# Column blocks of 152, 512 and 512 in the token stage, with the next tile's narrow block interleaved

### Which function is being tuned?

```python
# layer 1: one adapter for each sequence
base = einsum('bsi,oi->bso', x, weight) + bias
low = einsum('bsi,bri->bsr', x, lora_a[adapter_id])
y = base + scale * einsum('bsr,bor->bso', low, lora_b[adapter_id])
# layer 2: base product, plus two of eight LoRA experts
weights, selected = top_k(einsum('bsd,ed->bse', y, gate_w), 2)
weights = softmax(weights)
w_full = sum(one_hot(selected, 8) * weights[..., None], axis=2)
low = einsum('bsd,erd->ebsr', y, lora_A)
lora = einsum('ebsr,eor,bse->bso', low, lora_B, w_full)
out = x + (einsum('bsd,od->bso', y, base_w) + base_b) + 2.0 * lora
```

### What does the change do?

The blocks of the token stage become 152 columns (ranks and gate only), 512 and 512. Block 0 has no output columns any more, so that the expert products, the final additions and the last stores go by two blocks instead of three. The next tile's block 0 no longer stands as a run of 24 matmuls behind this tile's block 2: each of its matmuls follows one of this tile's block 2. The transpose of the weighted ranks moves to k-tile 5 of this mixed block. In the last tile block 2 stands alone, in the first block 0.

```diff
-OUT0 = 256
-TBLOCKS = [(0, GW - D + OUT0), (GW - D + OUT0, GW - (D - OUT0) // 2), (GW - (D - OUT0) // 2, GW)]
+TBLOCKS = [(0, GW - D), (GW - D, GW - D // 2), (GW - D // 2, GW)]
...
+OUT_BLOCKS = range(1, NB)
+NO = len(OUT_BLOCKS)
...
-                for n in range(NB):
-                    dve.wait_ge(s_out, NB * t + n + 1)
+                for n in OUT_BLOCKS:
+                    dve.wait_ge(s_out, NO * t + n)
                     slot = o_sb[:, h, out_cols(n)]
                     dve.tensor_tensor(slot, out_sums(h, n), slot, ALU.add).then_inc(s_free, 1)
...
-            def first_block(t, h, b, between=()):
+            def first_block(t, h, b):
                 pe.wait_ge(s_xlo, t + 1)
                 pe.wait_ge(s_as, b + 1)
-                block_sums(t, h, 0, between).then_inc(s_first, 1)
+                block_sums(t, h, 0).then_inc(s_first, 1)
+
+            def last_and_next_first(t, h, b_next, between):
+
+                lo2, hi2 = TBLOCKS[2]
+                lo0, hi0 = TBLOCKS[0]
+                pe.wait_ge(s_free, STAGE_A + NO * (t - 2) + 2)
+                pe.wait_ge(s_xlo, t + 2)
+                pe.wait_ge(s_as, b_next + 1)
+                for k in range(KT):
+                    for n, (a, m) in enumerate(PASSES):
+                        wide = pe.matmul(sums(h, 2), x[h][:, a, k, :], g[:, m, k, lo2:hi2], start=(k == 0 and n == 0),
+                                         stop=False, skip_group_check=True)
+                        if k == KT - 1 and n == 2:
+                            wide.then_inc(s_xused, 1)
+                        narrow = pe.matmul(sums(1 - h, 0), x[1 - h][:, a, k, :], g[:, m, k, lo0:hi0],
+                                           start=(k == 0 and n == 0), stop=False, skip_group_check=True)
+                    for after, step in between:
+                        if k == after:
+                            step()
+                narrow.then_inc(s_first, 1)
...
-                block_sums(t, h, 2, between=[(5, transpose_weighted)] if last else ()).then_inc(s_xused, 1)
+                if last:
+                    block_sums(t, h, 2, between=[(5, transpose_weighted)]).then_inc(s_xused, 1)
+                else:
+                    last_and_next_first(t, h, b + (h == TPB - 1), between=[(5, transpose_weighted)])
                 ins = stack_product(h, 2)
                 if h == TPB - 1:
                     ins.then_inc(s_cfree, 1)
-                if not last:
-                    first_block(t + 1, 1 - h, b + (h == TPB - 1), between=[(1, transpose_weighted)])
                 pe.wait_ge(s_lwl, t + 1)
-                for n in range(NB):
+                for n in OUT_BLOCKS:
                     expert_products(h, n)
```

More of the change, by code:

```diff
@@ L178, in out_cols @@
             lo, hi = TBLOCKS[b]
-            return slice(max(lo - R - EG, 0), hi - R - EG)
+            return slice(lo - R - EG, hi - R - EG)
         def ranks_first(ap):
@@ L187, in out_sums @@
         def out_sums(h, b):
-            return sums(h, b)[:, R + EG if b == 0 else 0:]
+            return sums(h, b)
         def split_high(act, out, raw):
@@ L272, in batch @@
                         load_c(lambda part: p_dram[part][bass.ds((b + 1) * R, R), :])
-                    sp.wait_ge(s_free, STAGE_A + NB * t + NB)
+                    sp.wait_ge(s_free, STAGE_A + NO * t + NO)
                     sp.dma_start(out[bass.ds(t, 1)].rearrange("t p w -> (t p) w"), o_sb[:, h, :]).then_inc(s_store[h], 16)
@@ L281, in _ @@
             for t in range(TILES - TPB, TILES):
-                for n in range(NB):
-                    sp.wait_ge(s_free, STAGE_A + NB * t + n + 1)
+                for n in OUT_BLOCKS:
+                    sp.wait_ge(s_free, STAGE_A + NO * t + n)
                     cols = out_cols(n)
@@ L286, in _ @@
             for h in range(2):
-                sp.wait_ge(s_store[h], 16 * (B - 1 + NB))
+                sp.wait_ge(s_store[h], 16 * (B - 1 + NO))
         @block.gpsimd
@@ L672, in block_sums @@
                 lo, hi = TBLOCKS[b]
-                pe.wait_ge(s_free, STAGE_A + NB * (t - 2) + b + 1)
+                if b:
+                    pe.wait_ge(s_free, STAGE_A + NO * (t - 2) + b)
                 for k in range(KT):
@@ L723, in tile @@
                     ins.then_inc(s_cfree, 1)
-                if not last:
-                    first_block(t + 1, 1 - h, b + (h == TPB - 1), between=[(1, transpose_weighted)])
                 pe.wait_ge(s_lwl, t + 1)
-                for n in range(NB):
+                for n in OUT_BLOCKS:
                     expert_products(h, n)
+            pe.wait_ge(s_free, STAGE_A - 2 * NB + 1)
             first_block(0, 0, 0)
```

### What did one profiled run look like?

The page is one execution under the profiler, slowest core; times in us unless marked ns, Lnnn a source line. Parts: engine busy times, 40 slices in busy tenths (PEclk is TensorE's granted clock), DMA queues, the critical chain, the costliest instruction groups (busy, mean ns, idle before and its releaser), DMA issues.

```text
span 366.3 us, 5706 instructions
## 1 busy us (share of the span) xinstructions
PE 357.6 (98%) x2030; PEld 355.8 (97%) x2030; DVE 165.8 (45%) x474; ACT 68.5 (19%) x151; POOL 18.3 (5%) x37
## 2 busy tenths in 40 slices
PE   4999999999999999999999999999999999999996
PEld 4899999999999999999999999999999999999996
DVE  2996956244335334343353433534345334453333
ACT  3755122212314202101011011010110102101010
POOL 1002050000040000000000000000000000000000
PEclk9999999999999999999999999999999999999999
DMA  7761332041013241440423413224143142341311
GB/s 219 260 214 57 84 107 99 1 172 57 0 57 116 48 165 58 139 152 23 182 79 105 171 57 140 98 99 172 57 139 118 54 172 82 115 161 35 116 57 57
DMA packets 15773, 39.31 MB, mean 107 GB/s; under 512 B 2067, under 2 KB 7315, under 8 KB 15764
## 3 DMA queue, kind: packets, MB, share of 16 engines
q1 hardware_dynamic: 15764, 39.20, 30.6%
HBM read 29.39 MB, written 10.10 MB: 108 GB/s over the span
## 4 chain that ended last, share of the span: by engine, by line
PE 96%; DMA 2%; SPq 1%; DVE 1%; ACT 0%; issue 0%
PE ps L676 56%; PE ps L637 24%; PE ps L626 6%; PE ps L698 6%; PE ps L692 2%; DMA wf_raw<-wf 2%; PE ps L716 0%; SPq L211 0%; DVE o_sb L594 0%; PE ps L653 0%; PE ps L707 0%; SPq L206 0%; DVE wf_hl L194 0%; ACT wc_hl L191 0%; DVE wc_hl L194 0%
## 5 line engine op out<-in xcount | busy, mean ns | idle before, releaser
L676 PE MATMUL ps<-g,x 128*128 128x384 f32 (+1 forms) x1152 | 219.7, 343 | 0.0
L676 PEld LDWEIGHTS ps<-g,x 128*128 128x128 f32 x1152 | 204.5, 188 | 1.1
L637 PE MATMUL ps<-wf_hl,wc_hl 128*128 128x388 f32 (+1 forms) x504 | 89.4, 338 | 0.0
L637 PEld LDWEIGHTS ps<-wf_hl,wc_hl 128*128 128x128 f32 x504 | 89.0, 188 | 0.0
L194 DVE TENSOR_TENSOR lw_hl<-ps,lw_hl 128x128 fp32r<-128x128 f32 x16 | 4.7, 291 | 66.0 <-ACT lw_hl L191 66.0
L626 PE MATMUL ps<-wf_hl,wc_hl 128*128 128x388 f32 (+1 forms) x144 | 27.2, 351 | 5.7 <-ACT wf_hl L191 4.9
L626 PEld LDWEIGHTS ps<-wf_hl,wc_hl 128*128 128x128 f32 x144 | 26.5, 197 | 6.0 <-ACT wf_hl L191 4.9
L457 DVE SCALAR_TENSOR_TENSOR bsum<-wf_hl,bc,bsum 128x388 f32<-128x388 f32 (+1 forms) x48 | 27.7, 620 | 0.8 <-DVE bsum L457 0.6
L194 DVE TENSOR_TENSOR g<-ps,g 128x388 fp32r<-128x388 f32 (+3 forms) x24 | 12.8, 556 | 29.6 <-ACT g L191 29.6
L594 DVE TENSOR_TENSOR o_sb<-ps,o_sb 128x384 f32<-128x384 f32 (+1 forms) x48 | 24.1, 513 | 2.2 <-PE ps L698 1.0
L698 PE MATMUL ps<-wc_hl,lw_hl 128*128 128x384 f32 (+1 forms) x144 | 25.0, 318 | 0.0
(11 more groups left out here) (50 smaller groups left out, 133.4 us busy)
## 6 DMA issues: line engine op xcount, KB each, us to landing
x_raw<-xT SPq DMA_DIRECT2D x16, 512.0 KB, 4.4
o_sb<-xr SPq DMA_DIRECT2D x16, 512.0 KB, 3.2
out<-o_sb SPq DMA_DIRECT2D x14, 512.0 KB, 2.7
wf_raw<-wf SPq DMA_DIRECT2D x7, 580.0 KB, 5.6
wc_raw<-wc SPq DMA_DIRECT2D x6, 512.0 KB, 3.2
c_st<-p_dram SPq DMA_DIRECT2D x21, 72.5 KB, 2.2
p_dram<-p_hl SPq DMA_DIRECT2D x2, 580.0 KB, 4.4
wf_raw<-wc SPq DMA_DIRECT2D x8, 128.0 KB, 3.8
```

The costliest lines, as they stand in the source:

```text
L637: ins = pe.matmul(out_block(odd, b), stationary(a, k), wf_moving[b][:, m, k, :], start=(k == 0 and n == 0), stop=(k == KT - 1 and n == 2))
L676: ins = pe.matmul(sums(h, b), x[h][:, a, k, :], g[:, m, k, lo:hi], start=(k == 0 and n == 0), stop=False, skip_group_check=True)
```

### How fast was the old version?

| | before |
|---|---|
| time, median of 3 runs | 368.19 us |
| time of the profiled execution | 368.09 us |
| its span | 366.3 us |
| PE busy | 357.6 us (98%), 2030 matmuls |
| DVE busy | 165.8 us (45%) |
| ACT busy | 68.5 us (19%) |
| granted TensorE clock | 9 of 9 in all 40 slices |

### Did it help?

The edit cost 4.0% of the run time.

| | before | after |
|---|---|---|
| time, median of 4 runs | 368.40 us (368.03 to 368.70) | 383.34 us (382.72 to 383.86) |
| profiled execution | 368.09 us | 383.86 us |
| its span | 366.3 us | 382.1 us |
| PE busy, matmuls | 357.6 us, 2030 | 372.9 us, 1982 |
| PEld busy | 355.8 us (97%) | 332.3 us (87%) |

The change makes the kernel slower: ratio 1.0405, 95% interval 1.0386 to 1.0425. In the two profiled executions the token stage grew by 14.9 us, which is the growth of the median. The other 0.95 us of the span lie in the first stage, whose code the change leaves alone and whose end falls anywhere from 122.23 to 123.62 us in the six profiles of this case. The granted clock is 9 of 9 in all 40 slices, as before.

A forecast was written before the change was run, and what follows sets the result against it. The prediction took TensorE to bound the kernel, by the spacing of its matmuls. +15 us for the matmuls of 152 columns and -0.3 us for fewer expert products led to 383 us, range 375 to 388, slower 0.85.

The forecast's parts named there:

- TensorE bounds the token stage: Token stage: TensorE has 96% of the span in the chain of waits, so only the spacing of its matmuls counts.
- a straight line through the cost of 256 and 384 columns: Token stage blocks: 0.44 ns a column, from 0.119 and 0.175 us, gives 0.232 us for 512 columns, 0.073 for 152.
- a floor set by the next weight load: Matmuls of 152 columns: the next matmul's load must hide under them, so each costs 0.11 to 0.12 us.
- A wide neighbour doesn't lift the floor: Interleaved block: a wide matmul ahead leaves the narrow one's cost, since a load appears to run under one matmul only.
- 24 matmuls in each of 16 tiles, 0.04 us each, make +15 us: Block 0 of the token stage: 384 matmuls of 152 columns, each about 0.04 us above the line, add 15 us.
- Six expert products of 512 columns for nine of 256 and 384 save 0.3 us: Expert products of each tile: six take 1.39 us against 1.41 for nine, -0.3 us in 16 tiles.
- The split of x and the token stack fit before the transpose asks for them: Behind the interleaved block: their chain (1.05 + 1.23 + 0.2 + 0.17 us) still fits, so evictions stay off the path.
- The rival: Transpose between 384-column matmuls: the 0.05 us are its own, no floor; about 367.7 us; faster 0.10, within 0.2% 0.05.

### Why was the prediction right?

**The main cause.** 383.34 us were measured where the kernel before took 368.40. The token stage has as many matmuls and as many streamed columns in its blocks as before, but 24 matmuls of each tile now stream 152 columns, and the 128 weight columns that the next matmul needs take longer to load (0.11 us) than 152 columns to stream (0.07 us). The difference is lost at every one of them. The number that shows it: with the weight columns of 23 of 24 wide matmuls halved (which leaves out half of the tokens of their block) and the streamed columns kept, the kernel took 369.94 us, and the pair of a wide and a narrow matmul 0.30 us in place of 0.34. Streaming 256 columns in the narrow matmuls in place of 152 cost only 3.7 us, where 104 more columns in 360 matmuls would by themselves cost 16.5.

Point by point:

- *TensorE bounds the token stage, and only the spacing of its matmuls counts.* Right. After the change too its runs of matmuls follow each other without a wait, matmuls hold over 98% of the token stage's chain, and the stage grew by 14.9 us, as the median did.
- *By columns alone the two sets of blocks cost the same; a straight line through the cost of 256 and 384 columns gives 0.232 us for 512 and 0.073 us for 152.* Right: 512 columns take 0.232 us (six in 1.39 us). 0.07 us was reached where the load was halved, and there a tile takes 244.55 - 229.47 = 15.08 us between the starts of its expert matmuls and the next tile's, almost as before the change (15.05 us).
- *A matmul of 152 columns costs 0.11 to 0.12 us, a floor set by the next weight load.* Right, at the low end: 0.34 - 0.232 = 0.11 us in a pair. The floor was read from one transpose of 128 columns between matmuls of 384. That it is the load and not a fixed cost of a matmul was an argument then; halving the load that must hide under the narrow matmul took 13.4 us away, while halving the load under the wide one (383.38 us) took nothing. The Trainium skill, page "TensorE: Matmul & The Clock Gate", section "LDWEIGHTS (loading the stationary operand)", puts a load at its columns divided by 1.2, in ns, an estimate of 107 ns for 128 columns; the 0.11 us between load starts agrees.
- *A wide neighbour doesn't lift the floor, since a load runs under one matmul only.* Right. The wide matmul's load begins when the narrow matmul begins, not earlier. With the narrow matmuls set apart as a run of their own the kernel took 384.03 us, and they cost 0.109 us each there: the interleaving is worth 0.7 us at most.
- *24 matmuls in each of 16 tiles, 0.04 us each, make +15 us.* Right in size: +14.9 us. The parts are a little different. The wide matmul's record is 36 ns longer in 360 pairs (13 us), and the first tile's 24 narrow matmuls, which stand alone, cost 0.9 us more than their columns. The prediction left one term out: the stack's product into the first block fell from 392 columns to 136, costs 0.11 us where the line gives 0.066, and adds 0.7 us in 16 tiles. A whole tile goes from 245.93 - 230.88 = 15.05 us to 236.45 - 220.52 = 15.93 us, from the start of one tile's expert matmuls to the next tile's. That the total came so close is partly luck: the narrow matmuls were priced a little high, and that made up for the product left out.
- *Six expert products of 512 columns for nine of 256 and 384 save 0.3 us.* Not borne out: six take 1.40 us, and nine took 1.39 to 1.41 in neighbouring tiles, so next to nothing was saved. The term had little weight in the sum.
- *The split of x and the token stack fit before the transpose asks for them.* Right, with little to spare. In one tile after the change ScalarE begins the split at 236.39 us, VectorE ends the token stack at 238.62 + 0.17 = 238.79, and the transpose's weight load begins at 239.01. That margin of 0.2 us was not a cost here; that a longer VectorE chain would become one is an expectation, which no run tested.
- *The rival, that the extra 0.05 us belong to the transpose and the time comes to 367.7 us,* fell: an excess of 0.04 us stands at 360 ordinary matmuls. Its numbers were a little off: the excess worked out from the rows is 0.06 us, and 368.19 less the 0.3 us for the expert products is 367.9.

### What carries over to other kernels?

Where weights change with every matmul, price a matmul at the longer of its own columns and the next matmul's weight load: here 128 weight columns cost 0.11 us, a matmul of 152 columns was only 0.01 us cheaper than one of 256, and blocks of 384 to 408 columns beat a mix of 152 and 512 with the same sum by 14.9 us. In this kernel a wide matmul ahead or behind did not pay for a narrow one, since each load began only with the matmul before its own. A small matmul already in the trace (a transpose between two long runs) prices this in advance: subtract the long ones from the distance between starts.

### What did the runs show of the hardware?

- The cost of a short matmul stands in the record of the next one. Narrow matmuls are recorded with 233 ns where their successor's load does not hide and with 232 where it was halved; the wide ones behind them are recorded with 434 ns in the first case, and with 399 both where their load was halved and where the narrow matmul was widened to 256 columns.
- The wide matmul is recorded as started 0.07 us after the narrow one, although 0.11 us pass between the start of its load and that of the next. So neither the start nor the duration of a matmul behind a short one tells its price, only the distance over a whole pair.
- The recorded length of a load (188 ns for 128 columns) is not its price either: 0.11 us between the starts of two loads is. The busy share of PEld even fell, from 97% to 87%, while loads began to bound part of the token stage.
- The Trainium skill, page "TensorE: Matmul & The Clock Gate", section "Back-to-back issue gap", has sustained distances of about 81 ns for 128 columns and 131 ns for 512. Here 512 columns took 0.232 us, more than that, and 152 took 0.11 us; for this kernel's matmuls the measurement decides.
